# VectorE makes all copies out of the ring bank in the attention stage, in place of ScalarE

## The chip, the cores and the metric

One Trainium2 chip, one core. The metric is the device time of one execution in microseconds (us). The kernel before took 1024.77 us (median of three runs, 1023.94 to 1026.46).

## The reference

An input of 16 sequences x 256 tokens x 128 channels, in fp32, goes through four layers. Each is `x = x + layernorm(layer(layernorm(x)))`:

1. a trajectory layer over differences of neighbouring tokens;
2. a mixture of 8 experts (128 to 512 to 128, ReLU), of which the last chosen one of the top two counts;
3. an attention layer with 16 heads of 64 and one key and value head shared by all (below);
4. a feed-forward layer, 128 to 512 (gated) to 512 to 512 to 128, with GELUs.

The change touches the third only:

```
xn = layernorm(x) * ln_g + ln_b                 # over the 128 channels
q  = xn @ w_q.T      (16 heads of 64)           # times scale**1.5
k, v = split(xn @ w_kv.T)                       # one head of 64 each
sim  = q @ k.T, causal                          # 16 x 256 x 256 a sequence
out  = softmax(sim) @ v @ w_out.T
x    = x + layernorm(layernorm(out) * lno_g + lno_b)
```

## The kernel before

All of `x` stays in SBUF as 32 tiles of 128 tokens. The program has three blocks one after the other: layer 1, then layers 2 and 3 in one block, then layer 4. In each block every engine has its own list of instructions, written out by hand, and engines wait for each other by semaphores. An engine works strictly in its own order, so an instruction that waits holds up everything behind it on its engine.

In the attention stage a sequence `b` is worked in 6 units. Units 2 and 5 hold the first 128 query rows of 8 heads (scores of 128x1024, 8 sums of 128), the other four hold the last 128 rows of 4 heads (4 sums of 256). Two units form a pair, and a sequence has three windows, w = 0, 1, 2. While window w turns, copies and multiplies units 2w and 2w+1, it makes the scores of the next pair: window 0 of (2, 3), window 1 of (4, 5), window 2 of (0, 1) of the next sequence, written (0', 1') in this document. A unit passes through:

- `scores` (TensorE, L1192) and `mask` (TensorE, L1202 or L1204) into PSUM, four banks, two for each unit of a pair;
- `largest` (VectorE, L956): the negated maximum of each head;
- `exponent` (ScalarE, L1046): exponential and sum of each head;
- `invert` (VectorE, L963): `rec`, the reciprocals of the sums;
- `weigh` (GpSimd, L780): the product with `rec`, in place;
- `turn` (TensorE, L1222): eight 128x128 transposes into two banks of PSUM, `ps_t`;
- `copy_turned`: `ps_t` to SBUF, ScalarE (L1053) for even units, VectorE (L968) for odd ones;
- `values` (TensorE, L1234, L1240) and `take_out` (ScalarE, L1061, L1065): the product with v, and its copy into `ot`.

One more PSUM bank, `ring` (512 columns), is used in turn for what prepares the next sequence and ends the last one. Its users on TensorE, in order: in window 0 the second half of the output projection of sequence b-1 (`project`, L1250) and the transposes of the normalised rows of b+1 (`turn_z`, L1160), then the first half of the projection and the keys and values (`keys`, L1165, L1167); in windows 1 and 2 four blocks of queries (`queries`, L1174). Each block may be written only when the one before has been read. The readers are, on ScalarE, `take_projection` (L1072, into `ob`), `take_z` (L1024, into `xf`, with scale and bias), `take_keys` (L1030, `kt`; L1031, `vv`) and `take_queries` (L1035, `qt`).

TensorE's order in window w is: scores of the next pair; turn(2w); masks of the next pair; a ring block (window 0: project and turn_z; else queries 2w-2); turn(2w+1); a second ring block (window 0: project and keys; else queries 2w-1); values of both units. VectorE's order: `largest` of both units of the next pair; copy_turned(2w+1); then pieces of other work with `invert` of the next pair's two units in between. These pieces are `feed_first` (window 0) and `feed_second` (window 1), which add the experts' rows of sequence b+2, `normalise` (window 2), and `tail_first` (window 1), `tail_second` (window 2) and `tail_third` (window 0 of the sequence after), the layer norms behind the projection. GpSimd's order: `weigh` of the next pair, then small powers and the gather of sequence b+3.

The stage runs from about 270 to 752 us; a loop holds sequences 3 to 12, and the others are written out. The first sequence's ring copies are made ahead of it, among the experts' work on ScalarE.

Of the kernel before, what the change touches and what calls it, by code (L numbers as in the profile page):

```python
# [69 lines left out]
def later(g, n):  # L70

    return not isinstance(g, int) or g >= n
# [63 lines left out]
def program(nc, x, guides, gate_wt, gate_b, w1t, b1, w2t, b2, wqt, wkt2, wvt, wot, ln_g, ln_b, lno_g, lno_b,  # L136
# [3 lines left out]
    with ExitStack() as whole:  # L140
# [462 lines left out]
        with ExitStack() as ph:  # L603
# [82 lines left out]
            def within(b, k):  # L686

                return not isinstance(b, int) or b + k < B
# [40 lines left out]
            with nc.Block() as block:  # L729
# [91 lines left out]
                def _(dve):  # L821
# [124 lines left out]
                    def normalise(n, slot):  # L946
                        dve.wait_ge(q["pow_x"], n + 1)
                        for h in range(HALVES):
                            dve.tensor_scalar(zb[slot][:, h * D:(h + 1) * D], row(n, h), mv_x[slot][:, h * 2:h * 2 + 1],
                                              rs_x[slot][:, h:h + 1], ALU.subtract, ALU.mult).then_inc(q["zb_ready"], 1)  # L950

                    def largest(b, u):

                        heads = heads_of(u)
                        dve.wait_ge(q["s_made"], b * UNITS + (u + 1))
                        dve.reduce_max(neg[u % 2][:, 0:heads], banks_of(u).rearrange("p (e k) -> p e k", e=heads), AX.X,  # L956
                                       negate=True).then_inc(q["max_ready"], 1)
# [7 lines left out]
                    def copy_turned(b, u):  # L965

                        dve.wait_ge(q["t_made"], b * UNITS + (u + 1))
                        dve.tensor_copy(pt[u % 2][:], ps_t[:]).then_inc(q["t_dve"], 1)  # L968

                    def attend(b, slot):  # L970
                        for w in range(WINDOWS):
                            following = pair(b, w + 1) if exists(b, w + 1) else []
                            for nb, nu in following:
                                largest(nb, nu)
                            copy_turned(b, 2 * w + 1)
                            if w == 0 and within(b, 2):
                                feed_first(b + 2, slot)
                            if w == 1 and later(b, 1):
                                tail_first(dve, b - 1, 1 - slot)
                            for nb, nu in following[0:1]:  # L980
                                invert(nb, nu)
                            if w == 0 and later(b, 2):
                                tail_third(dve, b - 2, slot)
                            if w == 1 and within(b, 2):
                                feed_second(b + 2, slot)
                            if w == 2 and within(b, 2):
                                normalise(b + 2, slot)
                            if w == 2 and later(b, 1):
                                tail_second(dve, b - 1, 1 - slot)
# [19 lines left out]
                    invert(0, 0)  # L1009
                    invert(0, 1)  # L1010
                    sequences(attend)(dve)
                    tail_third(dve, B - 2, 0)

                @block.scalar
                def _(act):
                    def copied(n, k):

                        return n * BLOCKS + k

                    def take_z(n, slot):  # L1020
                        act.wait_ge(q["ring_made"], copied(n, 1))
                        if later(n, 2):
                            take_projection(n - 2, slot, 1)
                        act.activation(xf[:], ring[:, 0:W], ACT.Identity, scale=lng[:, 0:1], bias=lnb[:, 0:1]).then_inc(q["ring_read"], 1)  # L1024

                    def take_keys(n, slot):
                        act.wait_ge(q["ring_made"], copied(n, 2))
                        if later(n, 2):
                            take_projection(n - 2, slot, 0)
                        act.activation(kt[slot][:], ring[:, W:2 * W], ACT.Copy)  # L1030
                        act.activation(vv[slot][:], ring[:, 0:HALVES * DH], ACT.Copy).then_inc(q["ring_read"], 1)  # L1031

                    def take_queries(n, slot, c):
                        act.wait_ge(q["ring_made"], copied(n, 3 + c))
# [32 lines left out]
                    def take_projection(b, slot, h):  # L1067
                        act.wait_ge(q["proj_made"], b * 2 + (2 - h))
                        if later(b, 2) and h == 1:
                            act.wait_ge(q["tail_own"], b * TAIL - (TAIL + 4))  # L1070
                        c = W if h == 1 else D
                        act.activation(ob[slot][:, h * D:(h + 1) * D], ring[:, c:c + D], ACT.Copy).then_inc(q["proj_read"], 1)  # L1072

                    def window(b, slot, w):
                        other, prep = 1 - slot, within(b, 1)
                        if w > 0:
                            take_out(b, w - 1)
                        elif later(b, 1):
                            take_out(b - 1, 2)
                        copy_turned(b, 2 * w)  # L1080
                        if prep:
                            if w == 0:
                                take_z(b + 1, other)
                            elif w == 1:
# [8 lines left out]
                        if prep:  # L1093
                            if w == 0:
                                take_keys(b + 1, other)
                            elif w == 1:
                                take_queries(b + 1, other, 1)
                            else:
                                take_queries(b + 1, other, 3)
                        elif w == 0:  # L1100
                            take_projection(b - 1, other, 0)
                        for nb, nu in following[1:2]:
                            exponent(nb, nu)

                    def attend(b, slot):
                        for w in range(WINDOWS):
# [23 lines left out]
                    for v in range(WAVES):  # L1130
# [1 line left out]
                    act.wait_ge(q["expert_ready"], WAVES)  # L1132
                    act.wait_ge(attn_loaded, 16 * 8)
                    along((0, turn_tile), (1, relu_even), hooks={
                        33: [lambda: take_z(0, 0)],
                        35: [lambda: take_keys(0, 0)],
                        37: [lambda: take_queries(0, 0, 0)],
                        39: [lambda: take_queries(0, 0, 1)],
# [7 lines left out]
                    take_projection(B - 1, 1, 1)  # L1146
                    take_projection(B - 1, 1, 0)

                @block.tensor
                def _(pe):  # L1150
# [512 lines left out]
```

## Time and profile before

| | |
|---|---|
| median of three runs | 1024.77 us |
| the profiled execution | 1025.15 us |
| its span, first to last instruction | 1023.4 us |
| TensorE busy (matmuls) | 880.1 us, 86% |
| VectorE busy | 629.9 us, 62% |
| ScalarE busy | 518.4 us, 51% |
| GpSimd busy | 376.7 us, 37% |

Times are of one execution recorded by the hardware profiler. PE is TensorE's matmuls, PEld its weight loads, DVE is VectorE, ACT ScalarE, POOL GpSimd. The ends of matmuls are modelled, so the start of the next group says more than the end of one. In a row of the timeline the first two numbers are the start and the length of a group of like instructions; brackets hold the idle time of the engine ahead of it and what ended it, and "x4" is the number of instructions.

### The profile page before, as it was taken

What the parts mean: (1) busy time and instruction counts of PE and PEld (TensorE: products, weight loads), DVE (VectorE), ACT (ScalarE), POOL (GpSimd) and SP (SyncE); (2) the same over time, 40 slices, a digit from 0 to 9 for tenths busy, and PEclk for the clock granted to TensorE, in tenths of its full rate; (3) what the DMA queues carried; (4) which work ended last, traced back from release to release, by engine and by line L of the source; (5) the groups of instructions that cost most, each with busy time, mean ns of one, the idle gap of its engine ahead of it and who ended that gap; (6) DMA issues with size and microseconds to landing.
All of it is one profiled execution on the core that took longest, in us unless ns stands there. A gap on an engine that the chain in (4) does not pass through costs nothing. (4 is left out here: it accounts for less than half of the span.)

```text
span 1023.4 us, 19462 instructions
## 1 busy us (share of the span) xinstructions
PE 880.1 (86%) x5848; PEld 707.4 (69%) x5848; DVE 629.9 (62%) x1843; ACT 518.4 (51%) x1650; POOL 376.7 (37%) x710
## 2 busy tenths in 40 slices
PE   3683507989899999999999999999869999999996
PEld 1353406978867777777777777777648888888885
DVE  7797684435456676776666667665466655546533
ACT  2335102333477776777767677777633243332431
POOL 5105156011165666667665665654520000000000
PEclk9895557998999999999999999999879999999999
DMA  9100016665510000000000000000000000000000
GB/s 316 62 1 0 0 36 194 177 180 148 155 47 6 7 6 2 6 5 5 5 5 5 3 3 5 5 1 1 1 1 1 11 1 11 11 10 10 1 11 20
DMA packets 39713, 37.79 MB, mean 37 GB/s; under 512 B 4993, under 2 KB 31457, under 8 KB 39265
## 3 DMA queue, kind: packets, MB, share of 16 engines
q1 hardware_dynamic: 37600, 32.81, 10.7%
q0 software_dynamic: 2048, 4.20, 1.4%
q8 instruction: 31, 0.51, 0.2%
q14 instruction: 34, 0.27, 0.1%
HBM read 26.77 MB, written 10.22 MB: 36 GB/s over the span
## 5 line engine op out<-in xcount | busy, mean ns | idle before, releaser
L780 POOL TENSOR_SCALAR pb<-pb,rec 128x128 f32<-128x128 f32 (+1 forms) x512 | 218.6, 446 | 193.5 <-DVE rec L963 193.4
L1046 ACT ACTIVATE pb<-ps_s,neg 128x128 f32<-128x128 f32 (+1 forms) x512 | 208.8, 450 | 6.7 <-DVE neg L956 6.7
L956 DVE TENSOR_REDUCE neg<-ps_s 128x4 f32<-128x1024 f32 (+1 forms) x96 | 113.2, 1220 | 96.1 <-PE ps_s L1204 74.3
L1192 PE MATMUL ps_s<-kt,qt 64*128 64x128 f32 (+1 forms) x1024 | 107.2, 341 | 21.4 <-ACT pb L1046 19.9
L1046 ACT ACTIVATION_READ_ACCUMULATOR pb<-ps_s,neg 128x1 f32 x512 | 122.0, 238 | 0.0
L1192 PEld LDWEIGHTS ps_s<-kt,qt 64*128 64x128 f32 x1024 | 77.6, 186 | 59.2 <-issue 47.5
L1222 PE MATMUL ps_t<-ident,pb 128*128 128x128 f32 x768 | 104.2, 279 | 4.4 <-ACT ot L1065 2.3
L1222 PEld LDWEIGHTS ps_t<-ident,pb 128*128 128x128 f32 x768 | 85.8, 143 | 22.6 <-issue 10.8
L1397 POOL TENSOR_TENSOR rs_out<-ve_out,neg_half 128x4 f32<-128x4 f32 x8 | 8.1, 1006 | 224.8 <-DVE ve_out L1466 224.8
L1053 ACT ACTIVATE pt<-ps_t 128x1024 f32<-128x1024 f32 x48 | 49.2, 1024 | 81.8 <-PE ps_t L1222 81.8
L968 DVE COPY pt<-ps_t 128x1024 f32<-128x1024 f32 x48 | 58.5, 1218 | 17.0 <-PE ps_t L1222 17.0
L1174 PE MATMUL ring<-xf,wq 128*128 128x256 f32 x256 | 67.9, 387 | 0.0
L1250 PE MATMUL ring<-wo,ot 128*128 128x128 f32 x512 | 64.0, 278 | 2.5 <-ACT ot L1065 1.1
L1250 PEld LDWEIGHTS ring<-wo,ot 128*128 128x128 f32 x512 | 59.7, 192 | 6.7 <-ACT xf L1024 4.2
L1441 DVE SCALAR_TENSOR_TENSOR hid<-bank_b,scl_f,gate 128x512 f32<-128x512 f32 x32 | 23.9, 747 | 64.4 <-PE bank_b L1536 61.4
L1523 ACT ACTIVATE top<-bank_b,scl_h 128x512 f32<-128x512 f32 x32 | 21.8, 690 | 67.3 <-PE bank_b L1536 67.3
L1311 PE MATMUL ps_s<-xt,w1b 128*128 128x128 f32 x368 | 51.9, 287 | 2.2 <-DVE ht L921 2.2
L1520 ACT ACTIVATE hid<-bank_a,scl_h 128x512 f32<-128x512 f32 x32 | 21.8, 690 | 61.1 <-PE bank_a L1536 61.1
L1534 PE MATMUL bank_b<-hl,high_h 128*128 128x512 f32 x128 | 50.6, 395 | 0.1
L1433 DVE CAST hh<-hid 128x512 fp32r<-128x512 f32 x64 | 27.2, 425 | 38.1 <-ACT hid L1520 37.0
L1534 PE MATMUL bank_a<-hl,high_h 128*128 128x512 f32 x128 | 50.6, 396 | 0.0
L1536 PE MATMUL bank_a<-hh,high_h 128*128 128x512 f32 x128 | 49.9, 390 | 0.0
(271 smaller groups left out, 1917.2 us busy)
## 6 DMA issues: line engine op xcount, KB each, us to landing
w1b<-in SPq DMA_DIRECT2D x46, 256.0 KB, 3.0
sorted_x<-zero SPq DMA_DIRECT2D x1, 2944.0 KB, 13.1
xin<-sorted_x SPq DMA_DIRECT2D x46, 64.0 KB, 2.6
sorted_y<-res SPq DMA_DIRECT2D x46, 64.0 KB, 2.7
xs<-in SPq DMA_DIRECT2D x4, 512.0 KB, 5.8
w<-in SPq DMA_DIRECT2D x1, 2048.0 KB, 18.2
w<-in SPq DMA_DIRECT2D x2, 1024.0 KB, 8.1
out<-xs SPq DMA_DIRECT2D x8, 256.0 KB, 2.3
```

The costliest lines, as they stand in the source:

```text
L780: last = pool.tensor_scalar(v, v, rec[u % 2][:, j:j + 1], 1.0, ALU.mult, ALU.mult)
L956: dve.reduce_max(neg[u % 2][:, 0:heads], banks_of(u).rearrange("p (e k) -> p e k", e=heads), AX.X, negate=True).then_inc(q["max_ready"], 1)
L968: dve.tensor_copy(pt[u % 2][:], ps_t[:]).then_inc(q["t_dve"], 1)
L1046: last = act.activation(pb[u % 2][:, c], s[:, c], ACT.Exp, bias=neg[u % 2][:, j:j + 1], accum_out=tot[u % 2][:, j:j + 1])
L1053: act.activation(pt[u % 2][:], ps_t[:], ACT.Copy).then_inc(q["t_act"], 1)
L1174: last = pe.matmul(ring[:, j * W:(j + 1) * W], wq[:, (2 * c + j) * P:(2 * c + j + 1) * P], xf[:], start=True, stop=True, skip_group_check= ...
L1192: pe.matmul(s[:, par * 512 + j * size:par * 512 + (j + 1) * size], qt[slot][m, p * W + rows:p * W + rows + P], kt[slot][m, 0:size], start= ...
L1222: last = pe.transpose(ps_t[:, to * P:(to + 1) * P], pb[u % 2][:, of * P:(of + 1) * P], ident[:])
L1250: last = pe.matmul(o, ot[:, c:c + P], wo[:, p * D:(p + 1) * D], start=(p == 0), stop=(p == PAIRS - 1), skip_group_check=True)
L1311: last = pe.matmul(bank_h[k % 2][:, m], w1b[k % WR][:, m], xt[k % 3][:], start=True, stop=True)
L1534: pe.matmul(out_ap, lh, rl, start=start, stop=False, skip_group_check=True)
L1536: return pe.matmul(out_ap, lh, rh, start=False, stop=stop, skip_group_check=True)
```

## The change

VectorE's list gets the four readers of the ring bank, ScalarE's loses them, apart from those of the first sequence. On VectorE `take_z` and the first copy of queries stand ahead of copy_turned(2w+1), `take_keys` and the second copy of queries behind it, ahead of all else in the window. The last two projection copies stand ahead of `tail_third` of the last but one sequence. The scale of the queries and the scale and bias of `xf` are done by `tensor_scalar`. The projection copy's wait for the tail's own semaphore goes, since both are now on one engine. On ScalarE the exponentials of a pair follow each other. TensorE's and GpSimd's lists are as before; on TensorE turn(2w) stays ahead of both masks.

```diff
+                    def take_projection(b, slot, h):
+                        dve.wait_ge(q["proj_made"], b * 2 + (2 - h))
+                        c = W if h == 1 else D
+                        dve.tensor_copy(ob[slot][:, h * D:(h + 1) * D], ring[:, c:c + D]).then_inc(q["proj_read"], 1)
+
+                    def take_z(n, slot):
+                        dve.wait_ge(q["ring_made"], n * BLOCKS + 1)
+                        if later(n, 2):
+                            take_projection(n - 2, slot, 1)
+                        dve.tensor_scalar(xf[:], ring[:, 0:W], lng[:, 0:1], lnb[:, 0:1], ALU.mult, ALU.add).then_inc(q["ring_read"], 1)
+
+                    def take_keys(n, slot):
+                        dve.wait_ge(q["ring_made"], n * BLOCKS + 2)
+                        if later(n, 2):
+                            take_projection(n - 2, slot, 0)
+                        dve.tensor_copy(kt[slot][:], ring[:, W:2 * W])
+                        dve.tensor_copy(vv[slot][:], ring[:, 0:HALVES * DH]).then_inc(q["ring_read"], 1)
+
+                    def take_queries(n, slot, c):
+                        dve.wait_ge(q["ring_made"], n * BLOCKS + (3 + c))
+                        dve.tensor_scalar(qt[slot][:, c * 512:(c + 1) * 512], ring[:], SCALE * SCALE, None, ALU.mult).then_inc(q["ring_read"], 1)
...
                     def attend(b, slot):
+                        other, prep = 1 - slot, within(b, 1)
                         for w in range(WINDOWS):
                             following = pair(b, w + 1) if exists(b, w + 1) else []
                             for nb, nu in following:
                                 largest(nb, nu)
+                            if prep and w == 0:
+                                take_z(b + 1, other)
+                            elif prep:
+                                take_queries(b + 1, other, 2 * w - 2)
+                            elif w == 0:
+                                take_projection(b - 1, other, 1)
                             copy_turned(b, 2 * w + 1)
+                            if prep and w == 0:
+                                take_keys(b + 1, other)
+                            elif prep:
+                                take_queries(b + 1, other, 2 * w - 1)
+                            elif w == 0:
+                                take_projection(b - 1, other, 0)
                             if w == 0 and within(b, 2):
                                 feed_first(b + 2, slot)
...
                     sequences(attend)(dve)
+                    take_projection(B - 1, 1, 1)
+                    take_projection(B - 1, 1, 0)
                     tail_third(dve, B - 2, 0)
...
                     def window(b, slot, w):
-                        other, prep = 1 - slot, within(b, 1)
                         if w > 0:
                             take_out(b, w - 1)
                         elif later(b, 1):
                             take_out(b - 1, 2)
                         copy_turned(b, 2 * w)
-                        if prep:
-                            if w == 0:
-                                take_z(b + 1, other)
-                            elif w == 1:
-                                take_queries(b + 1, other, 0)
-                            else:
-                                take_queries(b + 1, other, 2)
-                        elif w == 0:
-                            take_projection(b - 1, other, 1)
-                        following = pair(b, w + 1) if exists(b, w + 1) else []
-                        for nb, nu in following[0:1]:
-                            exponent(nb, nu)
...
+                        if exists(b, w + 1):
+                            for nb, nu in pair(b, w + 1):
+                                exponent(nb, nu)
```

## Rows read from the trace of the kernel before

**Rows 1.** Busy time of each engine in 30 us of the stage, then TensorE's clock
```profile
476.00:506.00 30.00, 28.72 (x224) 22.15 (x223) 20.64 (x53) 22.08 (x82) 19.17 (x42) 1.00 0.02 4
```

**Rows 2.** Waits from 440 to 700: who waited for whom, total, times, longest
```profile
PE ps_s L1192 <- ACT pb L1046: 10.1, 9, 1.1
...
POOL pb L780 <- DVE rec L963: 90.8, 45, 4.8
```

**Rows 3.** Groups by shape: busy us, mean ns, idle before (L1035: 440 to 640)
```profile
L873 DVE COPY r_acc<-ps_s 128x128 f32<-128x128 f32 x1 | 0.3, 281 | 0.0
...
L921 DVE TENSOR_SCALAR ht<-ps_s,b1c 128x128 f32<-128x128 f32 x92 | 26.0, 345 | 26.2 <-PE ps_s L1311 23.5 <-issue 2.7
...
L1441 DVE SCALAR_TENSOR_TENSOR hid<-bank_b,scl_f,gate 128x512 f32<-128x512 f32 x32 | 23.9, 747 | 64.4 <-PE bank_b L1536 61.4 <-ACT gate L1515 3.0
...
L1035 ACT ACTIVATE qt<-ring 128x512 f32<-128x512 f32 x27 | 16.5, 610 | 5.5 <-PE ring L1174 5.5
```

**Rows 4.** Timeline, window 1 of one sequence
```profile
524.77 0.48 PE L1204 MATMUL ps_s<-causal_r,ident_r 128*128 128x256 f32 x2
...
525.29 2.36 DVE L956 TENSOR_REDUCE neg<-ps_s 128x4 f32<-128x1024 f32 x2 [2.40 <-PE ps_s L1204]
...
527.57 1.22 DVE L968 COPY pt<-ps_t 128x1024 f32<-128x1024 f32 x1
...
529.68 0.17 DVE L963 RECIPROCAL rec<-tot 128x4 f32<-128x4 f32 x1
...
530.06 2.10 POOL L780 TENSOR_SCALAR pb<-pb,rec 128x256 f32<-128x256 f32 x4 [0.78 <-DVE rec L963]
```

**Rows 5.** Timeline, window 2 of the same sequence and the next scores
```profile
532.47 1.13 PE L1192 MATMUL ps_s<-kt,qt 64*128 64x256 f32 x8 [1.12 <-ACT pb L1046]
...
533.53 1.09 PE L1222 MATMUL ps_t<-ident,pb 128*128 128x128 f32 x8
...
534.38 0.72 PE L1204 MATMUL ps_s<-causal_r,ident_r 128*128 128x256 f32 x4
...
536.67 1.11 PE L1174 MATMUL ring<-xf,wq 128*128 128x256 f32 x4
...
539.58 2.33 PE L1192 MATMUL ps_s<-kt,qt 64*128 64x128 f32 x24
...
540.77 0.73 PEld L1192 LDWEIGHTS ps_s<-kt,qt 64*128 64x128 f32 x8 [0.23 <-ACT pb L1046]
```

**Rows 6.** Timeline, window 0 (the first row: the sequence before)
```profile
520.34 4.98 POOL L780 TENSOR_SCALAR pb<-pb,rec 128x128 f32<-128x128 f32 x12 [4.81 <-DVE rec L963]
...
542.69 0.71 PE L1202 MATMUL ps_s<-causal_r,ident_r 128*128 128x512 f32 x2
...
543.44 2.35 DVE L956 TENSOR_REDUCE neg<-ps_s 128x8 f32<-128x1024 f32 x2 [1.07 <-PE ps_s L1202]
...
546.64 2.05 PE L1250 MATMUL ring<-wo,ot 128*128 128x128 f32 x16
...
549.44 1.95 PE L1240 MATMUL ps_o<-pt,vv 128*64 128x256 f32 x16
...
549.82 2.46 POOL L780 TENSOR_SCALAR pb<-pb,rec 128x128 f32<-128x128 f32 x6 [4.74 <-DVE rec L963]
```

**Rows 7.** Busy time and clock beside short waits, columns as in rows 1
```profile
296.00:297.00 1.00, 0.29 (x2) 0.32 (x4) 0.20 (x1) 1.00 (x6) 0.00 (x0) 1.00 0.03 8
...
736.00:738.00 2.00, 0.82 (x4) 0.85 (x5) 0.20 (x1) 1.03 (x4) 2.00 (x6) 0.61 0.00 0
```

**Rows 8.** Timeline, the end of the stage and the first instruction behind it
```profile
746.99 0.60 DVE L573 TENSOR_SCALAR ob<-ob,mv_o,rs_o 128x128 f32<-128x128 f32 x2 [0.91 <-POOL rs_o L771]
...
749.00 0.17 DVE L601 COPY mv_all<-mv_o 128x4 f32<-128x4 f32 x1
...
750.20 0.28 ACT L1072 ACTIVATE ob<-ring 128x128 f32<-128x128 f32 x1 [2.14 <-PE ring L1250]
...
752.53 1.91 ACT L1525 ACTIVATE high_h<-w 128x2048 fp32r<-128x2048 f32 x1 [2.05 <-PEq L729]
```

More of the change, by code:

```diff
@@ L978, in attend @@
                             if w == 1 and later(b, 1):
-                                tail_first(dve, b - 1, 1 - slot)
+                                tail_first(dve, b - 1, other)
                             for nb, nu in following[0:1]:
@@ L988, in attend @@
                             if w == 2 and later(b, 1):
-                                tail_second(dve, b - 1, 1 - slot)
+                                tail_second(dve, b - 1, other)
                             for nb, nu in following[1:2]:
@@ L1015, in _, with take_z @@
                 def _(act):
[L1016 to L1023, printed above, removed]
+                    def take_z(n):
+                        act.wait_ge(q["ring_made"], n * BLOCKS + 1)
                         act.activation(xf[:], ring[:, 0:W], ACT.Identity, scale=lng[:, 0:1], bias=lnb[:, 0:1]).then_inc(q["ring_read"], 1)
                     def take_keys(n, slot):
-                        act.wait_ge(q["ring_made"], copied(n, 2))
-                        if later(n, 2):
-                            take_projection(n - 2, slot, 0)
+                        act.wait_ge(q["ring_made"], n * BLOCKS + 2)
                         act.activation(kt[slot][:], ring[:, W:2 * W], ACT.Copy)
@@ L1033, in take_queries @@
                     def take_queries(n, slot, c):
-                        act.wait_ge(q["ring_made"], copied(n, 3 + c))
+                        act.wait_ge(q["ring_made"], n * BLOCKS + (3 + c))
                         act.activation(qt[slot][:, c * 512:(c + 1) * 512], ring[:], ACT.Copy, scale=SCALE * SCALE).then_inc(q["ring_read"], 1)
@@ L1065, in take_out @@
                                 act.activation(ot[:, c:c + (512 if u in FIRST else 256)], bank_out(u), ACT.Copy).then_inc(q["o_read"], 1)
[L1067 to L1072, printed above, removed]
                     def window(b, slot, w):
-                        other, prep = 1 - slot, within(b, 1)
                         if w > 0:
@@ L1080, in window @@
                         copy_turned(b, 2 * w)
-                        if prep:
-                            if w == 0:
-                                take_z(b + 1, other)
-                            elif w == 1:
-                                take_queries(b + 1, other, 0)
-                            else:
-                                take_queries(b + 1, other, 2)
-                        elif w == 0:
-                            take_projection(b - 1, other, 1)
-                        following = pair(b, w + 1) if exists(b, w + 1) else []
-                        for nb, nu in following[0:1]:
-                            exponent(nb, nu)
[L1093 to L1103, printed above, removed]
+                        if exists(b, w + 1):
+                            for nb, nu in pair(b, w + 1):
+                                exponent(nb, nu)
                     def attend(b, slot):
@@ L1134, in _ @@
                     along((0, turn_tile), (1, relu_even), hooks={
-                        33: [lambda: take_z(0, 0)],
+                        33: [lambda: take_z(0)],
                         35: [lambda: take_keys(0, 0)],
```

2 lines of the change are left out of this document (removed).

## The prediction
> **What bounds the kernel now.** I first read the table of stretches. In the attention stage TensorE is busy 28.72 of 30 us at a granted clock of 1.00, ScalarE 22.08 and VectorE 20.64 [rows 1]. TensorE is the bound, with a little idle time. Second, the waits: what TensorE waits for is one thing, ScalarE's exponentials, 9 times in 9 sequences, 1.12 us each; GpSimd waits 45 times for VectorE's reciprocal (`rec`), 90.8 us in all [rows 2]. GpSimd's waits are idle time off the path, but the row says that whatever makes `rec` later makes `weigh` later by as much. Third, the timeline of one sequence. Its period is 549.82 - 520.34 = 29.48 us, the same `weigh` one sequence apart [rows 6]. I write "mask(4)" for the masks of the pair (4, 5) and cut the period at the masks:
> - mask(4) 524.77 to mask(0') 534.38 of the next sequence: 9.61 us (window 1, then the turning of unit 4) [rows 4, 5];
> - mask(0') to mask(2) 542.69: 8.31 us [rows 5, 6];
> - mask(2) to the next mask(4), 524.77 + 29.48 = 554.25: 11.56 us.
>
> **What the change moves.** Per sequence nine reads of the ring bank: four of 128x512 (queries), `xf` and `kt` of 128x256, `vv` and two `ob` of 128x128 leave ScalarE and enter VectorE's queue. No DMA, no TensorE or GpSimd instruction moves. ScalarE's four query copies take 610 ns each [rows 3]; ScalarE isn't the bound, so only the exponentials' delay counts. Removing the two copies between unit 4's turning and the end of unit 5's exponentials ends the latter about 0.6 + 0.5 us sooner, which removes the 1.12 us wait ahead of scores(1') and the 0.23 us ahead of scores(3) [rows 5]. That is all there is to gain: 1.35 us a sequence.
>
> **VectorE's prices.** The trace has no 128x512 copy out of PSUM on VectorE. From 281 ns for 128x128 [rows 3] and 1220 ns for 128x1024 (the copy of [rows 4]) a column costs 1.05 ns: 683 ns for 512, 415 for 256, and 345 + 133 = 478 for `xf`, whose pointer scalars resemble L921 [rows 3]. Bounds for 512: 610 (ScalarE's row for this very copy) and 747 (L1441, two inputs, one in PSUM). I take 683, on the line between VectorE's own rows. Two maxima take 2.36 and the copy starts 2.28 after the first of them [rows 4], so an instruction releases the engine 0.08 us before its end if the next needn't wait: 0.60 for a query copy, 1.14 for the large one.
> For ScalarE against VectorE the Trainium skill ("VectorE: DVE Perf Modes", The TRN2 errata) gives 172 + N cycles at 1.2 GHz against 120 + N at 0.96 for a PSUM source, an estimate of 658 ns for VectorE's copy and 570 for ScalarE's. It speaks against the move; by its 658 the sum below would be about 0.3 us lower, while this trace's 610 for ScalarE is longer than its 570.
>
> **Window 2, mask(0') to mask(2).** Today TensorE issues queries 3 at 536.67, 2.29 after mask(0') [rows 5]. It may only do so when queries 2 have been read. VectorE starts its first maximum 0.52 after the masks [rows 4], and `take_queries` stands behind both: 0.52 + 2.28 + 0.68, and 0.06 for the semaphore, is 3.54. Queries 3 come 1.25 later, and with them values(4), values(5) and the scores of window 0, which follow 2.91 later (539.58) [rows 5]. copy_turned(5) moves back by one query copy, to 0.52 + 2.28 + 0.60 + 1.22 = 4.62; values(5) needs it 1.9 after queries 3, at 5.5: hidden. `rec` of 0' now stands behind queries 3 too, which are there about 1.06 after TensorE begins them: 3.54 + 1.06 + 0.60 = 5.20, and with 0.38 to start and 2.10 of weighing [rows 4] that ends at 7.68; turn(0') is due at 3.54 + 2.91 + 2.06 = 8.51 (2.06 is 542.69 - 539.58, less 0.85 and 0.2): hidden, by 0.8. So +1.25, less the 0.2 that scores(3) no longer wait: **+1.05**.
>
> **Window 0, mask(2) to mask(4).** The maxima start 0.75 after mask(2) [rows 6], end at 3.03, then the first half of the projection (0.20) and `xf` (0.48) follow: 3.77 to 3.9, where ScalarE's own `xf` lets project(0) start at 3.95 today (546.64) [rows 6]. Even. Keys are then made as now, shortly before the values start at 6.75 (549.44) [rows 6]. But VectorE's `take_keys` waits for them, and behind it are queued `feed_first`, `rec` of unit 2, `tail_third` and `rec` of unit 3. From 6.85: projection, `kt` and `vv` 0.20 + 0.33 + 0.20 = 0.73; `feed_first` 0.98, as the same five instructions of `tail_first` between the copy and `rec`: 529.68 - 527.57 - 1.13 [rows 4]; `rec` at 8.56, where today it is at about 6.7 (0.4 before 549.82). GpSimd starts 0.4 later and takes 4.98 - 2.10 = 2.88 for eight heads [rows 4, 6]: 11.84, and TensorE's turn(2), 0.1 for the semaphore, at 11.95. Its masks stand 0.85 behind (533.53 to 534.38) [rows 5]: 12.80 in place of 11.56: **+1.24**. Today turn(2) is limited by TensorE alone.
>
> **Window 1, mask(4) to turn(4).** Today 533.53 - 524.77 = 8.76, of which 1.12 is the exponentials' wait. After: 0.52 + 2.28 + 0.60 (queries 0) + 2.11 (copy and `tail_first` [rows 4]) + 0.60 (queries 1) puts `rec` of unit 4 at 6.11; + 0.38 + 2.10 + 0.1 makes turn(4) 8.7. TensorE's own way is as long: queries 1 at 0.52 + 2.28 + 0.68 + 0.06 = 3.54, scores 2.91 later, 2.2 for both: 8.65. **0**: one wait takes the place of another, and the gain is eaten here.
>
> **Sum.** +2.29 us a period, to 31.8. Sequences 1 to 13: 13 x 2.29 = 29.8. Sequence 0 has no projection ahead of its keys: window 2's 1.05 and an estimated 0.3. Sequence 14 has no `feed_first`: 1.05 + (1.24 - 0.98) = 1.3. Sequence 15 prepares nothing: 0.2. At the end `tail_third(14)` now stands behind the last projection copies. It ran from 746.99 to 749.17, beside them; the last copy ends at 750.48 and the next stage starts at 752.53 [rows 8]. It would end near 752.7, the barrier 2.2 later. Nothing else waits for it sooner. Total 29.8 + 1.35 + 1.3 + 0.2 + 2.2 = 34.9. The profiled execution took 1025.15 us (span 1023.4 and 1.75 around it), 0.38 over the median of 1024.77, so the time is 1025.15 + 34.9, **1060 us**. If only window 2's or only window 0's loss comes, it is 1025 + 14 + 2 + 2.2 + 1 = 1044; if no instruction of VectorE overlaps the next (0.08 for each of some nine on the way) and a query copy takes 747, a period adds 3.2: 1073.
>
> **Rivals.**
> - *The gain comes through (8%).* The waits for the exponentials go and VectorE has room: it is busy 69% [rows 1]. Then 14 x 1.35 = 18.9 less 2.2: 1025.15 - 16.7 = 1008. For it: that wait is TensorE's only listed one [rows 2]. Against: VectorE's queue is in order, and the two maxima (2.28) alone outlast the 2.29 - 0.52 at which queries 3 are issued. It comes only if queries 2 are read 1.25 us sooner than the two maxima let them be, and if `rec` of unit 2 is at most 0.6 later than today: turn(2) starts 0.85 ahead of mask(4), at 523.92, and its weighing ends at 520.34 + 2.88 = 523.22 [rows 4, 6].
> - *Even (4%).* Window 2's loss comes, window 0's is absorbed, and window 1 keeps its 1.1 us gain: 1025 to 1028. Against: window 1's chain through `tail_first` is as long as the wait was.
> - *The clock falls (12%).* After the change TensorE waits about 1.3 us at turn(2), 1 at queries 1 and at turn(5) or queries 3. In the stretch that ends the stage, waits in a row (0.82 of 2 us busy) come with a granted clock of 0.61 in the mean, a mixture of the levels of 2.4 and 1.2 GHz [rows 7]. Against: beside the wait at 296, busy 0.29 of 1 us, it stays 1.00 [rows 7]. If the low level held over half of window 1's 7.6 us of TensorE work (8.76 less 1.12), 3.8 us would be added, of which I estimate half to lie beside VectorE's chain: a sequence loses 2 us more, and the time is 1060 + 14 x 2 = 1088. By the Trainium skill ("TensorE: Matmul & The Clock Gate", HAM oscillation — how this bites in real kernels) a loop whose waits let the clock fall pays that in every turn; the end of this stage agrees in that the fall follows waits.
> - *The change doesn't unload ScalarE.* The first sequence's copies stay there; that is one of sixteen and changes nothing above. The remaining 6% are dearer copies than 747 ns, by contention with GpSimd or ScalarE: 1065 to 1080.
>
> **Chances.** The forecast 70% (its own range 1044 to 1073), clock 12%, gain 8%, even 4%, dear copies 6%. A measurement of this kernel tells a change from none at about 0.3%, 3 us. Slower 0.88, same 0.04, faster 0.08. The range runs from 1040 to 1085, which leaves out the gain, the even case and the dearer half of the clock's.
>
> **What would show it.** In the trace after: a period of some 31.8 us in the same steady state; TensorE waiting at turn(2) for `weigh` (1.2 to 1.4 us each), at queries 1 and 3 for VectorE's copies (about 1 us, 0.3 at turn(5) if GpSimd is the later), and no wait of scores for exponentials; a ring copy of 128x512 on VectorE at 0.68; VectorE idle ahead of `take_keys`; windows 1, 2, 0 longer by 0, 1.05 and 1.24; the next stage 2.2 us later than the last projection alone would let it. It is wrong if the period stays at 29.5 or less, if `rec` of unit 2 stands ahead of need, or if the granted clock leaves 1.00 between 300 and 700.

## The result, and the profile after

The changed kernel takes 1060.37 us (median of four runs, 1058.77 to 1061.83), the kernel before 1025.51 beside it: a ratio of 1.034 (95% interval 1.032 to 1.036). The forecast was 1060. The profiled execution took 1060.13 us with a span of 1058.3, 34.9 more than the span before.

The page shows where VectorE's work went and who waits. First the engines' busy time, then groups of instructions: busy time and mean ns of one, and behind the second bar the idle time ahead of them and what ended it:

```profile
PE 881.1 (83%) x5848; PEld 706.2 (67%) x5848; DVE 686.2 (65%) x1980; ACT 474.0 (45%) x1513; POOL 377.5 (36%) x710
...
L1221 PE MATMUL ps_t<-ident,pb 128*128 128x128 f32 x768 | 104.9, 280 | 41.7 <-POOL pb L780 37.2
...
L1191 PE MATMUL ps_s<-kt,qt 64*128 64x128 f32 (+1 forms) x1024 | 97.4, 334 | 2.2 <-ACT pb L1075 2.2
...
L1173 PE MATMUL ring<-xf,wq 128*128 128x256 f32 x256 | 68.8, 391 | 15.0 <-DVE qt L972 14.2
```

TensorE's work is what it was (881.1 us). Its wait for the exponentials, 19.9 us on the page before, is down to 2.2. In its place stand 37.2 us of waits for `weigh` ahead of the transposes, and 14.2 ahead of the queries, where the row before has none. The waits from 440 to 700 us say the same for the steady state, where [rows 2] has one line for TensorE, 10.1 us:

```profile
PE ps_t L1221 <- POOL pb L780: 22.2, 24, 1.6
PE ring L1173 <- DVE qt L972: 6.7, 8, 0.8
...
DVE ob L955 <- PE ring L1166: 16.1, 9, 1.8
```

The stretch of [rows 1], 476 to 506 us: TensorE 26.22 in place of 28.72, VectorE 22.46 in place of 20.64, clock 1.00 in both.

```profile
476.00:506.00 30.00, 26.22 (x206) 20.52 (x204) 22.46 (x54) 18.43 (x72) 18.74 (x39) 1.00 0.01 4
```

VectorE's copies by shape (mean ns after the comma), which [rows 3] did not have:

```profile
L972 DVE TENSOR_SCALAR qt<-ring 128x512 f32<-128x512 f32 x60 | 41.1, 685 | 1.7
L955 DVE COPY ob<-ring 128x128 f32<-128x128 f32 x32 | 9.3, 290 | 30.2 <-PE ring L1166 24.6 <-PE ring L1249 5.6
L961 DVE TENSOR_SCALAR xf<-ring,lng,lnb 128x256 f32<-128x256 f32 x15 | 8.0, 535 | 0.0
```

The timeline of windows 1 and 2 of one sequence in the changed kernel (start, length), which answers to [rows 4, 5]:

```profile
544.57 0.48 PE L1203 MATMUL ps_s<-causal_r,ident_r 128*128 128x256 f32 x2
...
545.09 2.36 DVE L978 TENSOR_REDUCE neg<-ps_s 128x4 f32<-128x1024 f32 x2 [2.33 <-PE ps_s L1203]
...
547.37 0.68 DVE L972 TENSOR_SCALAR qt<-ring 128x512 f32<-128x512 f32 x1
547.96 1.21 DVE L990 COPY pt<-ps_t 128x1024 f32<-128x1024 f32 x1
...
548.10 1.13 PE L1173 MATMUL ring<-xf,wq 128*128 128x256 f32 x4 [0.84 <-DVE qt L972]
...
549.27 0.69 DVE L972 TENSOR_SCALAR qt<-ring 128x512 f32<-128x512 f32 x1
...
550.86 0.17 DVE L985 RECIPROCAL rec<-tot 128x4 f32<-128x4 f32 x1
...
553.40 1.09 PE L1221 MATMUL ps_t<-ident,pb 128*128 128x128 f32 x8 [0.37 <-POOL pb L780]
...
554.25 0.72 PE L1203 MATMUL ps_s<-causal_r,ident_r 128*128 128x256 f32 x4
...
556.61 1.09 PE L1221 MATMUL ps_t<-ident,pb 128*128 128x128 f32 x8 [0.77 <-POOL pb L780]
557.04 0.68 DVE L972 TENSOR_SCALAR qt<-ring 128x512 f32<-128x512 f32 x1
...
557.78 1.13 PE L1173 MATMUL ring<-xf,wq 128*128 128x256 f32 x4
...
560.71 2.03 PE L1191 MATMUL ps_s<-kt,qt 64*128 64x128 f32 x24
...
563.52 0.71 PE L1201 MATMUL ps_s<-causal_r,ident_r 128*128 128x512 f32 x2
```

What is to be seen: a query copy can't start before both maxima are done (547.37, 557.04), and TensorE's second block of queries starts 0.06 behind its end. The reciprocal of unit 4 comes 6.29 us after mask(4), and the turning 2.5 after that.

The same for window 0, as in [rows 6]. The first two lines are of the sequence before: 540.49 and 572.53 are the same weighing, one sequence apart.

```profile
540.49 5.00 POOL L780 TENSOR_SCALAR pb<-pb,rec 128x128 f32<-128x128 f32 x12 [6.32 <-DVE rec L985]
...
543.73 1.09 PE L1221 MATMUL ps_t<-ident,pb 128*128 128x128 f32 x8 [1.64 <-POOL pb L780]
...
570.22 1.95 PE L1239 MATMUL ps_o<-pt,vv 128*64 128x256 f32 x16
570.41 0.29 DVE L955 COPY ob<-ring 128x128 f32<-128x128 f32 x1 [1.81 <-PE ring L1166]
...
572.13 0.20 DVE L985 RECIPROCAL rec<-tot 128x8 f32<-128x8 f32 x1
...
572.53 4.99 POOL L780 TENSOR_SCALAR pb<-pb,rec 128x128 f32<-128x128 f32 x12 [6.33 <-DVE rec L985]
```

VectorE stands idle for 1.81 us until the keys are made, and only then come the copies, `feed_first` and the reciprocal of unit 2. TensorE waits 1.64 us for its weighing.

The period is 32.04 us (572.53 - 540.49) in place of 29.48. Cut at the masks, in us, in the loop's steady state, with the kernels of the experiments:

| | window 0: mask(2) to mask(4) | window 1: to mask(0') | window 2: to mask(2) | first to last of these masks |
|---|---|---|---|---|
| before | 11.55 | 9.60 | 8.31 to 8.41 | 450.0 |
| after | 13.08 | 9.68 | 9.27 | 484.8 |
| queries only | 11.55 | 9.69 to 9.80 | 9.27 | 464.5 |
| window 0 only | 13.08 | 9.60 | 8.31 to 8.41 | 471.0 |
| keys behind rec | 11.38 | 9.68 | 9.27 | 462.1 |
| query between maxima | 13.08 | 9.69 | 8.92 | 478.9 |
| both orders | 11.38 | 9.69 | 8.91 | 455.8 |
| rec early | 11.38 to 11.66 | 8.67 | 8.47 | 437.0 |
| before, rec early | 11.56 | 9.62 | 8.32 to 8.41 | 450.3 |

The last column runs from mask(2) of sequence 0 to mask(4) of sequence 15. Its starts of masks are read from the timelines, as 544.57, 554.25 and 563.52 above.

### The profile page after: what moved, and what is told of

The parts are those of the page before. It is cut to its first block and busy times, and to the rows that moved or that the text cites. A ratio compares the mean times of both kernels' runs of the same rounds, so it can differ in the third digit from the quotient of the medians.

```text
span 1058.3 us, 19440 instructions
## 1 busy us (share of the span) xinstructions
PE 881.1 (83%) x5848; PEld 706.2 (67%) x5848; DVE 686.2 (65%) x1980; ACT 474.0 (45%) x1513; POOL 377.5 (36%) x710
## 5 line engine op out<-in xcount | busy, mean ns | idle before, releaser
L1221 PE MATMUL ps_t<-ident,pb 128*128 128x128 f32 x768 | 104.9, 280 | 41.7 <-POOL pb L780 37.2
L1075 ACT ACTIVATION_READ_ACCUMULATOR pb<-ps_s,neg 128x1 f32 x512 | 116.2, 227 | 0.0
L1191 PE MATMUL ps_s<-kt,qt 64*128 64x128 f32 (+1 forms) x1024 | 97.4, 334 | 2.2 <-ACT pb L1075 2.2
L1173 PE MATMUL ring<-xf,wq 128*128 128x256 f32 x256 | 68.8, 391 | 15.0 <-DVE qt L972 14.2
L1173 PEld LDWEIGHTS ring<-xf,wq 128*128 128x128 f32 x256 | 44.7, 189 | 26.7 <-DVE qt L972 22.1
L1310 PEld LDWEIGHTS ps_s<-xt,w1b 128*128 128x128 f32 x368 | 48.0, 204 | 3.1 <-issue 2.8
```

The source lines that it names most:

```text
L1075: last = act.activation(pb[u % 2][:, c], s[:, c], ACT.Exp, bias=neg[u % 2][:, j:j + 1], accum_out=tot[u % 2][:, j:j + 1])
L1173: last = pe.matmul(ring[:, j * W:(j + 1) * W], wq[:, (2 * c + j) * P:(2 * c + j + 1) * P], xf[:], start=True, stop=True, skip_group_check= ...
L1191: pe.matmul(s[:, par * 512 + j * size:par * 512 + (j + 1) * size], qt[slot][m, p * W + rows:p * W + rows + P], kt[slot][m, 0:size], start= ...
L1221: last = pe.transpose(ps_t[:, to * P:(to + 1) * P], pb[u % 2][:, of * P:(of + 1) * P], ident[:])
L1310: last = pe.matmul(bank_h[k % 2][:, m], w1b[k % WR][:, m], xt[k % 3][:], start=True, stop=True)
```

## The experiments

Two theories stood against each other. Theory of places: each copy costs time only by what is late behind it in VectorE's queue. Theory of load: VectorE has too much to do in all. A third question was what the end of the stage costs.

### The two halves of the change, one at a time

Only the queries' copies moved (from the kernel before; VectorE's list is shown, and ScalarE's loses the same calls):

```diff
                             for nb, nu in following:
                                 largest(nb, nu)
+                            if within(b, 1) and w > 0:
+                                take_queries(b + 1, 1 - slot, 2 * w - 2)
                             copy_turned(b, 2 * w + 1)
+                            if within(b, 1) and w > 0:
+                                take_queries(b + 1, 1 - slot, 2 * w - 1)
```

> Kernel before, with only the four query copies of each sequence on VectorE, in the places they have in the changed kernel; window 0's readers stay on ScalarE. Theory of places: each added copy costs only where something late stands behind it in VectorE's queue. Window 2 pays its 0.96 us (queries 3 wait for queries 2, which wait for both maxima), window 1 stays at about 9.65, window 0 at 11.3 to 11.55: a period of 30.2 to 30.5 and 1036 to 1041 us. Rival, theory of load: VectorE slows the kernel because it has too much to do as a whole; with 20.6 + 2.7 of 29.5 us of work it should still fit, so the time stays within 3 us of the kernel before (1022 to 1028).

Only window 0's readers moved (VectorE's list again; the last two projection copies of the stage move too, ahead of `tail_third` as in the changed kernel):

```diff
                                 largest(nb, nu)
+                            if within(b, 1) and w == 0:
+                                take_z(b + 1, 1 - slot)
+                            elif w == 0:
+                                take_projection(b - 1, 1 - slot, 1)
                             copy_turned(b, 2 * w + 1)
+                            if within(b, 1) and w == 0:
+                                take_keys(b + 1, 1 - slot)
+                            elif w == 0:
+                                take_projection(b - 1, 1 - slot, 0)
```

> Kernel before, with only window 0's readers of the ring bank (both projection copies, xf, kt, vv) on VectorE, in the places of the changed kernel; the queries stay on ScalarE. Theory of places: window 0 grows by 1.5 us (the reciprocal of unit 2 stands behind the keys' copies), windows 1 and 2 stay at 9.6 and 8.3 to 8.4 with ScalarE's exponentials still ahead of scores(1'): 1046 to 1050 us, and with the queries' part the two losses add up to the whole 35. Theory of load: 1.6 us of added work a sequence is less than the queries' 2.7, so this one should cost less than the other kernel, and both less than half of 35.

Measured: 1039.35 us (ratio 1.0142, interval 1.0121 to 1.0163) and 1045.87 (1.0205, 1.0184 to 1.0226), 1025.14 before. The first is where the theory of places had it; the second is 0.1 below its range. TensorE's waits from 440 to 700, first queries only, then window 0 only:

```profile
PE ps_t L1222 <- POOL pb L780: 10.6, 18, 0.8
PE ring L1174 <- DVE qt L954: 7.7, 10, 0.8
```

```profile
PE ps_t L1240 <- POOL pb L780: 14.5, 9, 1.6
PE ps_s L1210 <- ACT pb L1074: 9.0, 8, 1.1
```

Queries on VectorE: the waits in windows 1 and 2, up to 0.8, and none for the exponentials. Window 0 on VectorE: one wait of 1.6 a sequence at turn(2), and the exponentials' 1.1 is still there. By the masks the two cost 14.5 and 21.0 us over the stage, together 35.5, against 34.8 for the whole change. So they add up, and the half with less work on VectorE (0.29 x 2 + 0.54 + 0.42 + 0.28 = 1.8 us a sequence against 4 x 0.685 = 2.7) costs more. The theory of load had the first at no cost and the second cheaper than the first: both wrong.

### The same instructions in another order

`take_keys` behind `feed_first` and the reciprocal of unit 2 (from the changed kernel):

```diff
                             copy_turned(b, 2 * w + 1)
-                            if prep and w == 0:
-                                take_keys(b + 1, other)
-                            elif prep:
+                            if prep and w > 0:
                                 take_queries(b + 1, other, 2 * w - 1)
-                            elif w == 0:
-                                take_projection(b - 1, other, 0)
...
                             for nb, nu in following[0:1]:
                                 invert(nb, nu)
+                            if prep and w == 0:
+                                take_keys(b + 1, other)
+                            elif w == 0:
+                                take_projection(b - 1, other, 0)
```

> Changed kernel, with take_keys moved behind feed_first and the reciprocal of unit 2 in window 0 on VectorE; the same instructions in all. Theory of places: rec of unit 2 comes at about 6.0 after mask(2) in place of 8.6, its weighing ends at 9.5, ahead of turn(2) at 10.6; window 0 falls from 13.08 to about 11.5, the others stay (9.68, 9.27): a period near 30.5, 1037 to 1041 us. Theory of load: VectorE's work is unchanged, so the period stays near 32 and the time at 1057 to 1062.

Measured: 1038.66 us (1.0141, 1.0116 to 1.0166), 22 less than the changed kernel. The timeline of this kernel, window 0 whose mask(2) starts at 549.24:

```profile
555.23 0.20 DVE L985 RECIPROCAL rec<-tot 128x8 f32<-128x8 f32 x1
555.63 3.06 POOL L780 TENSOR_SCALAR pb<-pb,rec 128x128 f32<-128x128 f32 x8 [3.71 <-DVE rec L985]
...
559.77 1.09 PE L1221 MATMUL ps_t<-ident,pb 128*128 128x128 f32 x8
```

The reciprocal comes 5.99 after mask(2), in place of 8.61, and turn(2) follows the scores without a wait. From 476 to 506 us VectorE is busier here than in the changed kernel (23.78 of 30 us against 22.46), since it does the same work in less time. Place, not load, shown for window 0.

The first query copy between the two maxima (from the changed kernel):

```diff
-                            for nb, nu in following:
+                            for nb, nu in following[0:1]:
+                                largest(nb, nu)
+                            if prep and w > 0:
+                                take_queries(b + 1, other, 2 * w - 2)
+                            for nb, nu in following[1:2]:
                                 largest(nb, nu)
                             if prep and w == 0:
                                 take_z(b + 1, other)
-                            elif prep:
-                                take_queries(b + 1, other, 2 * w - 2)
```

> Changed kernel, with the first query copy of windows 1 and 2 between the two maxima in place of behind both; the same instructions. Theory of places: queries 2 are read 1.1 us sooner, but turn(5) still waits for unit 5's weighing until 2.36 after mask(0'), so queries 3 start at 3.2 in place of 3.5: window 2 gains only 0.3. Window 1 keeps its 9.68, since the work ahead of unit 4's reciprocal is the same in sum. 1054 to 1058 us. Rival: queries 2 alone set window 2; then it falls by its whole 0.96 and the time to 1045 to 1049. Theory of load: no change, 1058 to 1062.

Measured: 1054.32 us (1.0295, 1.0267 to 1.0322). Window 2 goes from 9.27 to 8.92, 0.35 of its 0.96: the queries' wait is gone, and the one for unit 5's weighing stays, as here in window 2 of this kernel (masks at 552.09), first VectorE's copy of queries 2 and then turn(5):

```profile
553.75 0.68 DVE L972 TENSOR_SCALAR qt<-ring 128x512 f32<-128x512 f32 x1
...
554.45 1.09 PE L1223 MATMUL ps_t<-ident,pb 128*128 128x128 f32 x8 [0.78 <-POOL pb L780]
```

So window 2 had two reasons of nearly equal length. The rival that the queries alone set it falls.

Both moves together:

> Changed kernel with both moves together: take_keys behind the reciprocal of unit 2 in window 0, and the first query copy of windows 1 and 2 between the maxima. Theory of places: the two savings add (22.8 us and 6.0 us over the stage by the masks of the two kernels with one move each): windows of 11.4, 9.68 and 8.9, 1030 to 1034 us, still slower than before, since window 1's reciprocal of unit 4 stands behind both query copies and tail_first. Theory of load: the savings don't add; 1037 or more.

Measured: 1033.32 us (1.0078, 1.0053 to 1.0102). By the masks 29.0 us less than the changed kernel, against 22.8 + 6.0 for the moves alone. They add up, and the kernel is still slower than the one before.

### Reciprocals as early as the exponentials

The last step moves `invert`, which is what GpSimd waits for. It starts from the kernel with both moves. The second query copy thereby comes behind the first reciprocal, and `normalise` ahead of the second:

```diff
                             copy_turned(b, 2 * w + 1)
-                            if prep and w > 0:
-                                take_queries(b + 1, other, 2 * w - 1)
-                            if w == 0 and within(b, 2):
-                                feed_first(b + 2, slot)
-                            if w == 1 and later(b, 1):
-                                tail_first(dve, b - 1, other)
                             for nb, nu in following[0:1]:
                                 invert(nb, nu)
+                            if w == 0 and within(b, 2):
+                                feed_first(b + 2, slot)
                             if prep and w == 0:
                                 take_keys(b + 1, other)
+                            elif prep:
+                                take_queries(b + 1, other, 2 * w - 1)
                             elif w == 0:
                                 take_projection(b - 1, other, 0)
+                            if w == 1 and later(b, 1):
+                                tail_first(dve, b - 1, other)
+                            if w == 2 and within(b, 2):
+                                normalise(b + 2, slot)
+                            for nb, nu in following[1:2]:
+                                invert(nb, nu)
                             if w == 0 and later(b, 2):
                                 tail_third(dve, b - 2, slot)
                             if w == 1 and within(b, 2):
                                 feed_second(b + 2, slot)
-                            if w == 2 and within(b, 2):
-                                normalise(b + 2, slot)
                             if w == 2 and later(b, 1):
                                 tail_second(dve, b - 1, other)
-                            for nb, nu in following[1:2]:
-                                invert(nb, nu)
```

> As the kernel with both moves, and in each window the reciprocal of the pair's first unit right behind copy_turned, that of the second ahead of tail_third, feed_second and tail_second: VectorE does all the copies out of the ring bank, with the same instructions as in the changed kernel. Theory of places: nothing of VectorE's is late any more, ScalarE's exponentials come early enough, and TensorE runs without waits: windows of about 11.3, 8.5 and 8.2, a period of 28.0 to 28.3 in place of 32.04, 1004 to 1012 us, faster than the kernel before by 1.3 to 2%. Theory of load: VectorE has 25 of 28 us to do and sets a period near 29.5 or more, 1025 or slower.

Measured: 1012.47 us (0.9877, 0.9842 to 0.9913): 0.5 above the range expected, and faster than both kernels; against the kernel before it gains 1.2%, where 1.3 to 2% were expected. The busy times of this kernel in the same stretch:

```profile
476.00:506.00 30.00, 29.42 (x233) 22.30 (x230) 25.36 (x64) 18.60 (x72) 19.95 (x42) 1.00 0.02 4
```

VectorE does 25.36 of 30 us, the most of the kernels so far, and TensorE waits the least (29.42 busy). Over eight whole sequences, mask(2) to mask(2), VectorE does 191.6 of 256.4 us in the changed kernel and 194.0 of 229.3 here: nearly the same work, in less time. The theory of load is refuted for this amount of work. The period is 28.5 to 28.8, a little over the 28.0 to 28.3 expected. With copy_turned behind both maxima and the query copy between them, values(5) starts only when it is done, 1.15 us after values(4) at 529.80, where the kernel before has 0.91 (537.71 to 538.62):

```profile
529.68 1.21 DVE L990 COPY pt<-ps_t 128x1024 f32<-128x1024 f32 x1
...
530.95 1.08 PE L1235 MATMUL ps_t<-pt,vv 128*64 128x512 f32 x4
```

In every second sequence of the loop window 0 is longer besides, 11.66 in place of 11.38. There VectorE's first maximum starts 1.10 us after mask(2) in place of 0.74 (535.86 after 534.76, 506.99 after 506.25), so `xf` is late and TensorE waits for it:

```profile
538.91 2.05 PE L1251 MATMUL ring<-wo,ot 128*128 128x128 f32 x16 [0.33 <-DVE xf L961]
```

The control: the kernel before, all copies on ScalarE, with the reciprocals moved in the same way.

> Kernel before, all copies on ScalarE, with the reciprocals moved as in the kernel with early reciprocals. Theory of places: what TensorE waits for in the kernel before is ScalarE's exponentials, which this doesn't touch: windows 11.55, 9.6, 8.35 as before, 1023 to 1028 us. If the early reciprocals alone bring a gain of 10 us or more, the move of the copies isn't what makes the kernel with early reciprocals fast.

Measured: 1025.17 us (0.999, 0.9971 to 1.0008), windows as before. So the early reciprocals gain nothing where the exponentials are the wait, and the move of the copies costs 35 us where the reciprocals are behind them. Only together do they give the 1.2%, with the two earlier moves in place; what each of the moved reciprocals, or the second query copy behind the first of them, brings by itself was not measured.

### The end of the stage

`tail_third` of sequence 14 ahead of the last two projection copies (from the changed kernel):

```diff
                     sequences(attend)(dve)
+                    tail_third(dve, B - 2, 0)
                     take_projection(B - 1, 1, 1)
                     take_projection(B - 1, 1, 0)
-                    tail_third(dve, B - 2, 0)
```

> Changed kernel, with tail_third of sequence 14 ahead of the last two projection copies, as it stood beside them before. By the prediction's step for the end (2.2 us), the next stage should start 2.2 us sooner after the last projection copy; by the trace of the changed kernel, where it starts 2.69 after that copy's start in place of 2.33, only 0.3 to 0.4 sooner. To be read from the gap alone; the whole time should move by less than 1 us.

The end in the changed kernel (last projection copy, end of `tail_third`, first instruction of the next stage), and below in this one:

```profile
785.60 0.29 DVE L955 COPY ob<-ring 128x128 f32<-128x128 f32 x1 [2.14 <-PE ring L1249]
...
787.81 0.17 DVE L601 COPY mv_all<-mv_o 128x4 f32<-128x4 f32 x1
788.29 1.91 ACT L1524 ACTIVATE high_h<-w 128x2048 fp32r<-128x2048 f32 x1 [7.32 <-PEq L729]
```

```profile
788.69 0.29 DVE L955 COPY ob<-ring 128x128 f32<-128x128 f32 x1 [2.15 <-PE ring L1249]
789.71 1.91 ACT L1524 ACTIVATE high_h<-w 128x2048 fp32r<-128x2048 f32 x1 [6.76 <-PEq L729]
```

From the start of the copy to the next stage: 2.33 before [rows 8], 2.69 after, 1.02 here. Neither 2.2 sooner nor 0.3 to 0.4: it is 1.67 sooner. Both expectations missed. Behind the last copy, `tail_third` costs most of what the prediction said, but the changed kernel has 1.31 of it back (2.33 against 1.02), with which nobody had reckoned. Nor is 1.67 a net gain: ahead of both copies, `tail_third` holds up the first, and TensorE waits 1.49 for it in place of 0.38. That leaves 0.56. The single run took 1062.52 us, of which nothing can be read.

That ScalarE no longer makes the last copy isn't what gives the 1.31. In the kernel with only the queries moved ScalarE still makes it, and the next stage starts 0.83 after its end, where the kernel before and the control have 2.05:

```profile
766.34 0.28 ACT L1080 ACTIVATE ob<-ring 128x128 f32<-128x128 f32 x1 [2.14 <-PE ring L1250]
767.45 1.91 ACT L1525 ACTIVATE high_h<-w 128x2048 fp32r<-128x2048 f32 x1 [0.83 <-PEq L729]
```

In those two kernels one packet of the DMA queue that the profile calls `q14 instruction` lies in the gap (in the kernel before 750.48 to 752.53), and in the gap of none of the other nine. That this is what makes the 2.05 isn't shown:

```profile
q14 instruction: 1, 0.01, 0.9%
```

The same idea in the fastest kernel:

```diff
                     take_projection(B - 1, 1, 1)
+                    tail_third(dve, B - 2, 0)
                     take_projection(B - 1, 1, 0)
-                    tail_third(dve, B - 2, 0)
```

> The kernel with early reciprocals, and at the end of the stage tail_third of sequence 14 between the last two projection copies, beside TensorE's last projection. In the changed kernel the next stage starts 2.69 us after the start of the last projection copy, with tail_third behind that copy; in the one that had tail_third ahead of both, 1.02. If the end costs what stands on VectorE behind that copy, the gap here is 1.0 again, and the copy itself isn't later by more than 0.2, as tail_third (2.2) is about as long as the projection (2.05): 1.5 us gained, 1009 to 1013 us. If the gap depends on something else, it stays at 2.3 to 2.7.

Measured: 1012.61 us (0.9872, 0.9855 to 0.9889), against 1012.47 without it. The gap is what was expected:

```profile
738.97 0.29 DVE L955 COPY ob<-ring 128x128 f32<-128x128 f32 x1
740.06 1.91 ACT L1526 ACTIVATE high_h<-w 128x2048 fp32r<-128x2048 f32 x1 [5.73 <-PEq L729]
```

It is 1.09, against 2.68 in the kernel without. But from the last mask(4) to that copy the two executions took 20.95 and 19.78: four matmuls of TensorE's last values took 1.92 us in one, at a granted clock of 0.50 (the 1.2 GHz level), and 1.02 in the other, where the clock was back at 1.00. A gain of 1.6 us isn't told from none by these runs' medians.

## Why the prediction was right, and where its steps missed

The bound, the queue that loses and the two windows that pay were right, and are shown by taking them apart. That the total agrees to 0.4 us is luck: some of its terms were too small and one too large.

- *The gain of 1.35 a sequence, eaten in window 1.* Shown. The scores hardly wait for exponentials any more (2.2 us in the whole execution), and window 1 is 9.68 in place of 9.60; forecast was no change. The reciprocal of unit 4 is at 6.29 after mask(4), forecast 6.11: TensorE makes queries 1 until 549.23 (548.10 + 1.13), and VectorE can copy them only then, 0.16 later than the sum had it.
- *Window 2, +1.05.* Measured +0.86 to +0.96. Queries 3 start 3.53 after mask(0'), forecast 3.54. The 0.1 to 0.2 less came behind them: from the scores to mask(2) it is 2.81 (560.71 to 563.52), where the sum had 2.91. What was missed: turn(5) waits 0.77 for unit 5's weighing, so that a second reason stood right behind the first. The prediction named it in passing (0.3) and didn't price it; the query between the maxima brought only 0.35 for that.
- *Window 0, +1.24.* Measured +1.53. The reciprocal of unit 2 is at 8.61 after mask(2), forecast 8.56. The term that was mis-sized is the weighing of eight heads: 2.88, found by taking the 2.10 of four long heads from a row of twelve. From GpSimd's start to turn(2) it is 3.24 (540.49 to 543.73) where the sum had 2.98. Of the 4.98 us in that row of twelve the four long heads take 1.8, not 2.10: the 2.10 came from another window. Unit 3's weighing alone takes 1.85 in the kernel with the keys behind rec:

```profile
559.74 1.85 POOL L780 TENSOR_SCALAR pb<-pb,rec 128x256 f32<-128x256 f32 x4 [1.05 <-DVE rec L985]
```

- *Sequence 0, +1.35.* Measured +1.6. The 0.3 for its window 0 was 1.12. With no projection between, TensorE's keys wait 1.10 for `xf`, which now stands behind both maxima; but the scores then have no exponentials to wait for (0.87 in the kernel before), and without a further wait turn(2) would be only 0.13 late. The other 0.99 is its wait for the weighing of unit 2, whose reciprocal stands behind the keys' copies and `feed_first` here too:

```profile
282.72 0.70 PE L1164 MATMUL ring<-xf,wk 128*128 128x256 f32 x2 [1.10 <-DVE xf L961]
...
288.64 1.09 PE L1221 MATMUL ps_t<-ident,pb 128*128 128x128 f32 x8 [0.99 <-POOL pb L780]
```

- *Sequences 14 and 15, +1.5.* Measured +1.17 and -0.21.
- *The end, +2.2.* Measured +0.36 from the last copy to the next stage. The step that failed: it took the 2.05 us between the last copy's end and the next stage [rows 8] as a cost that stays. It was 0.31 behind the end of `tail_third`, and 0.83 behind ScalarE's own last copy in the kernel with only the queries moved. `tail_third` itself ended 2.38 after the start of the last copy, forecast 2.5.
- *Balance.* Stage by the masks +34.8 (forecast 32.7), of it sequences 1 to 13 +32.2 (forecast 29.8); the end +1.6 (0.36 and 1.24 ahead of the last copy, at the lower clock for longer), the start of the stage -0.65 and layer 4 -0.86, in which nothing changed: 34.9. Errors of 2 us cancelled.
- *Prices.* A query copy took 685 ns, forecast 683. The estimate from the Trainium skill ("VectorE: DVE Perf Modes", The TRN2 errata) was 658: the line between VectorE's own rows was nearer. `xf` took 535, forecast 478: it has two operands of one value per partition where L921 has one, to which the 57 ns may be due.
- *Rivals.* The gain came only when the reciprocals moved too. The even case did not come, since window 0 absorbed nothing, nor did dearer copies. The clock stayed at 1.00 in the steady state, in spite of waits of 1.64 and 0.84 us in each turn.

## What to carry to other kernels

Before work is moved to an engine with room, write down its queue in order and ask of each moved instruction what it waits for and which signal stands behind it: here 1.8 us of work cost 1.5 us a sequence only because it waited for the keys ahead of a reciprocal that another engine needed. Where the busy share says that an engine has room, look for another order before giving up: the same instructions took 1060, 1033 and 1012 us. After each move look for the second reason right behind the first; its length, not that of the first, says what the move will bring.

## What was not expected of the hardware

- What lies between two blocks isn't a constant. The next block's first instruction came 2.05 us after the end of ScalarE's last copy in the kernel before [rows 8] and in the control, but 0.83 after it with only the queries moved, 0.31 after the end of VectorE's `tail_third` in the changed kernel, and 0.73 and 0.80 after VectorE's last copy in the two kernels with another end. The cause is open.
- VectorE's instructions follow each other 0.08 us before the end of the one ahead, also where the next has a wait that is already met (547.37 + 0.68 to 547.96 is 0.09). The sum rests on this; the prediction put 13 us on whole lengths and a dearer copy together.
- The kernel with early reciprocals takes 11.38 and 11.66 for window 0 in turn, once in each half of the loop's body. The longer one holds the 0.33 that TensorE waits for `xf`; why VectorE's first maximum starts 0.36 later there is left open.
